# Edge ends by a one-hot product in every second group, sums of powers on TensorE, and new instruction lists

**Trace summary.** The page is one execution under the profiler, slowest core; times in us unless marked ns, Lnnn a source line. Parts: engine busy times, 40 slices in busy tenths (PEclk is TensorE's granted clock), DMA queues, the critical chain, the costliest instruction groups (busy, mean ns, idle before and its releaser), DMA issues.

```text
span 683.1 us, 9229 instructions
## 1 busy us (share of the span) xinstructions
PE 572.6 (84%) x2958; PEld 488.7 (72%) x2958; DVE 461.0 (67%) x1256; ACT 341.0 (50%) x805; POOL 226.6 (33%) x223
## 2 busy tenths in 40 slices
PE   3899599989999999978883898999999999475942
PEld 3668477958777999767762678898879987464731
DVE  6957893638547682679898596356464376796775
ACT  4784456553353772427572546645416444472313
POOL 3282365102463022323474234604530005413012
PEclk9899989989999999989898899999999999796866
DMA  8200000100010003102203104000000001203004
GB/s 253 86 1 1 0 1 5 38 4 9 1 31 1 1 12 113 62 1 62 63 1 123 63 1 123 1 1 1 1 0 1 2 1 55 69 1 123 1 0 123
DMA packets 28549, 24.60 MB, mean 36 GB/s; under 512 B 3786, under 2 KB 22730, under 8 KB 28500
## 3 DMA queue, kind: packets, MB, share of 16 engines
q1 hardware_dynamic: 27060, 19.25, 9.2%
q0 software_dynamic: 1440, 4.72, 2.3%
HBM read 15.58 MB, written 8.39 MB: 35 GB/s over the span
## 4 chain that ended last, share of the span: by engine, by line
PE 61%; DVE 24%; ACT 6%; POOL 4%; issue 3%; DMA 1%; SPq 0%; ACTq 0%; DVEq 0%; POOLq 0%
PE bank L1380 32%; PE bank L1687 12%; DVE stats L1191 6%; PE bank L1604 5%; PE bank L1603 4%; PE bank L1580 2%; PE bank L1590 2%; ACT XF L919 2%; PE bank L1660 2%; POOL small L636 2%; DVE XF L1284 1%; ACT ZH L687 1%; DVE XF L1243 1%; DVE XF L1238 1%; POOL ZL L613 1%
## 5 line engine op out<-in xcount | busy, mean ns | idle before, releaser
L613 POOL TENSOR_TENSOR ZL<-XF,ZH 128x512 fp32r<-128x512 f32 x64 | 82.7, 1326 | 150.8 <-ACT ZH L687 150.8
L636 POOL TENSOR_TENSOR small<-small,minus_half 128x8 f32<-128x8 f32 x32 | 54.9, 1716 | 201.7 <-DVE small L1184 201.7
L919 ACT ACTIVATE XF<-XF,small 128x128 f32<-128x128 f32 x128 | 52.1, 485 | 81.6 <-POOL small L638 54.4
L687 ACT ACTIVATE ZH<-bank 128x128 fp32r<-128x128 f32 (+1 forms) x112 | 35.3, 321 | 97.4 <-PE bank L1380 96.8
L1163 DVE TENSOR_TENSOR ZL<-bank,ZH 128x128 fp32r<-128x128 f32 (+1 forms) x112 | 37.9, 346 | 68.1 <-ACT XF L687 59.2
L1380 PE MATMUL bank<-QH,YR 128*128 128x384 f32 x256 | 75.9, 337 | 0.0
L1604 PE MATMUL bank<-ZL,BTH 128*128 128x512 f32 x192 | 71.3, 402 | 0.0
L1603 PE MATMUL bank<-ZH,BTH 128*128 128x512 f32 x144 | 58.4, 406 | 1.4 <-POOL ZL L613 1.1
L1191 DVE BATCH_NORM_STATS2 stats<-XF 128x6 f32<-128x128 f32 x256 | 55.9, 281 | 2.2
L1687 PE MATMUL bank<-ZH,RH 128*128 128x512 f32 x128 | 51.1, 399 | 2.2 <-POOL ZL L613 1.7
L1687 PE MATMUL bank<-ZH,RL 128*128 128x512 f32 x128 | 50.7, 396 | 0.0
(11 more groups left out here) (280 smaller groups left out, 1505.2 us busy)
## 6 DMA issues: line engine op xcount, KB each, us to landing
XF<-in_x SPq DMA_DIRECT2D x16, 256.0 KB, 4.1
XT<-in_xT SPq DMA_DIRECT2D x16, 256.0 KB, 3.7
x_rows<-XF SPq DMA_DIRECT2D x16, 256.0 KB, 2.4
out_x<-XF SPq DMA_DIRECT2D x16, 256.0 KB, 2.8
XF<-in_adj SPq DMA_DIRECT2D x4, 256.0 KB, 3.1
late<-in_L_gnn_W SPq DMA_DIRECT2D x1, 448.0 KB, 3.7
Z<-x_rows,ends_at POOLq DMA_INDIRECT x16, 3.6
Q<-in_L_gnn_w_neigh SPq DMA_DIRECT2D x2, 64.0 KB, 4.8
```

The lines of the kernel that those rows point to most:

```text
L613: g.tensor_tensor(lo, whole, raw(hi), ALU.subtract).then_inc(pool_done[s], 1)
L636: g.tensor_tensor(sm[:, 6, :], sm[:, 5, :], minus_half[:, :], ALU.pow).then_inc(pool_done[s], 1)
L687: return A.activation(out_, in_, ACT.Copy, **more)
L919: A.activation(to[s][:, a, b, :], src[s][:, a, b, :], ACT.Identity, bias=sm[:, 0, at_c:at_c + 1], scale=sm[:, 6, at_c:at_c + 1]).then_inc( ...
```

**Timings so far.**

- median of 3 runs: 685.09 us (684.54 to 687.49)
- profiled execution: 684.92 us, span 683.1 us
- mean granted TensorE clock: 0.93
- TensorE busy: 572.6 us, 84% of the span
- VectorE busy: 461.0 us, 67%
- ScalarE busy: 341.0 us, 50%
- GpSimd busy: 226.6 us, 33%
- chain that ended last: PE 61%, DVE 24%, ACT 6%, POOL 4%, issue 3%, DMA 1%

**Reference program.**

```python
def euler_step(h, _):                                   # L1, 8 times
    ax = jnp.einsum('nm,bmd->bnd', adj_mx, h)
    f = alph * 0.5 * (ax - h) + h @ w_eff - h + x0
    return (h + dt * f, None)

Qs = Xq[:, src]                                         # L3, E = 256 edges
Kt = Xq[:, dst]
e = jnp.einsum('behd,hd->beh', jax.nn.leaky_relu(Qs + Kt, LRELU_SLOPE), a)
e = e + jnp.log(A0[src, dst] + EPS)[None, :, None]
...                                                     # softmax over edges of one source
Vt = Xv[:, dst].transpose(1, 0, 2, 3)
Y = jax.ops.segment_sum(attn[..., None] * Vt, src, num_segments=n)
```

**Modification.** For groups 1 and 3 (stream 1) store, gather and sum of rows are replaced. A matrix HOT (nodes x 512) has, for each edge, the source plus destination one-hot in columns 0 to 255 and the destination one-hot in columns 256 to 511. ScalarE copies the normalised rows to a high part, VectorE subtracts for the low part, and TensorE multiplies both by HOT, which gives the transposed rows of the edge ends at once. Groups 0 and 2 keep the store and the gather.

In set-up, SV is computed by a recurrence in products and copies on TensorE and ScalarE (`w_sums`, with U = I - V); the scaling for `b_lo`, the scaling of the adjacency and the mean of the FC weights move from VectorE to ScalarE, some small operations to GpSimd. The lists of all engines are redrawn.

```diff
+            def w_sums(i):                                   # TensorE
+                k = EULER_STEPS - 1 - 2 * i
+                dt_ident = SV[:, EULER_STEPS - 1, :]
...
+                first, second = sum_bank[i][:, D:2 * D], sum_bank[i][:, 0:D]
+                if i == 3:
+                    last = products(second, [(U, SV[:, 1, :]), (dt_ident, VC[:, 1, :]), (ident[:, :], ident[:, :])])
+                else:
+                    products(first, [(U, SV[:, k, :]), (dt_ident, VC[:, k, :])])
+                    last = products(second, [(UU, SV[:, k, :]), (U_DT, VC[:, k, :]), (dt_ident, VC[:, k - 1, :])])
+                last.then_inc(w_pe_done, 1)
...
-            def w_sums():                                    # VectorE
...
-                for p in range(1, EULER_STEPS):
...
-                    for k in range(EULER_STEPS - p):
-                        v.scalar_tensor_tensor(SV[:, k, :], v_p, DT * comb(k + p, k), SV[:, k, :],
-                                               ALU.mult, ALU.add).then_inc(dve_chain, 1)
...
+            def w_hot():                                     # VectorE
...
+                for a in range(NB):
+                    node = node_cols[:, a:a + 1]
+                    link(v.tensor_scalar(HOT[:, a, E:2 * E], bank[0][3][:, E:2 * E], node, None, ALU.is_equal))
+                    v.scalar_tensor_tensor(HOT[:, a, 0:E], bank[0][3][:, 0:E], node, raw(HOT[:, a, E:2 * E]),
+                                           ALU.is_equal, ALU.add).then_inc(w_dve_done, 1)
...
             def x3(turn, s):                                 # VectorE
+                if s == 1:
+                    for a in range(NB):
+                        dv.wait_ge(x3_hi, turn * NB + a + 1)
+                        ins = v.tensor_tensor(ZL[s][:, a, :, :], X[s][:, a, :, :], raw(ZH[s][:, a, :, :]), ALU.subtract)
...
+            def x3(turn, s):                                 # ScalarE
+                for a in range(NB):
...
+                    copy(ZH[s][:, a, :, :], X[s][:, a, :, :]).then_inc(x3_hi, 1)
...
+            def by_ends(turn, s):                            # TensorE
...
+                for a in range(NB):
+                    pt.wait_ge(x3_hi, turn * NB + a + 1)
+                    for b in range(GB):
...
+                        T.matmul(bank[s][b][:, :], ZH[s][:, a, b, :], HOT[:, a, :], start=a == 0, stop=False)
+                for h in range(2):
+                    pt.wait_ge(dve_done[s], turn * len(dve_steps) + after(dve_steps, 0, "ends_sum", h))
+                    for b in range(GB):
+                        for a in range(2 * h, 2 * h + 2):
+                            last = T.matmul(bank[s][b][:, :], ZL[s][:, a, b, :], HOT[:, a, :], start=False,
+                                            stop=a == NB - 1)
...
             def gather(turn, s):
+                if s == 1:
+                    by_ends(turn, s)
+                    return
...
             "tensor":                                        # before, set-up and end
-                w.adj w.low w.chk w.v 0.neigh1 w.pw0 w.r2 w.pw1 0.conv1 w.pw2 w.r3 w.rt 0.pair2 0.neigh2 1.neigh1
-                0.step1 1.awake.7 0.t1 1.conv1 0.step2 w.end 0.tz.0 1.pair2 0.tz.1 0.lot.0 0.tz.2
...
-                3.t1 2.giant2 3.step2 3.tz.0 3.tz.1
-                3.lot.0 3.tz.2 2.t2 3.lot.1 3.tz.3 3.lot.2 3.lot.3 2.l2.0 2.l2.1 2.l2.2 3.giant1
-                2.l2.3 3.giant2 3.t2 3.l2.0 3.l2.1 3.l2.2 3.l2.3 2.gather 2.qv 2.score 2.spread
-                2.wout 3.gather 3.qv 2.scatter 3.score 3.spread 3.wout 3.scatter
+                w.adj w.low w.chk w.v w.pw0 0.neigh1 w.r2 0.conv1 w.pw1 w.pw2 w.s0 0.pair2 0.neigh2 w.s1 w.r3 w.s2
+                w.rt w.s3 0.step1 0.t1 1.neigh1 0.step2 1.awake.7 w.end 0.tz.0 1.conv1 0.tz.1
...
+                3.t1 2.giant2 3.step2 3.tz.0 2.t2 3.tz.1 2.l2.0 2.l2.1 3.lot.0 3.tz.2 2.l2.2 2.l2.3
+                3.lot.1 3.tz.3 3.lot.2 3.lot.3 3.giant1 2.gather 2.qv 2.score 3.giant2 2.spread
+                2.wout 3.t2 3.l2.0 3.l2.1 3.l2.2 3.l2.3 2.scatter 3.gather 3.qv 3.score 3.spread
+                3.wout 3.scatter
```

More of the change, by code:

```diff
@@ L1 @@
 from contextlib import ExitStack
+from functools import partial
 from math import comb
@@ L199, in build_program @@
         adj_rows = scratch("late", [EB, N])
+        at["late"] = regions["late"].shape[1] - N
+        by_end = scratch("late", [2 * EB, P])
+        HOT = twin("HOT", [VC, SV, FJV], F32R)[:, 0:NB * 2 * E].rearrange("p (a k) -> p a k", k=2 * E)
         src_col = col("src_col", 2 * EB).rearrange("p (e k) -> p e k", k=2)
         picked = col("picked", EB)
+        node_cols = col("node_cols", NB)
         FCN, CENTRE, V = FJV[:, 0, :], FJV[:, 1, :], FJV[:, 2, :]
-        a_col, d_col, fcb_col, alpha, tmp_a, tmp_b, tmp_c, mean_col, shift_col = (
-            col(x, n) for x, n in (("a", 1), ("d", 1), ("fcb", 1), ("alpha", NB), ("tmp_a", NB), ("tmp_b", NB),
+        a_col, d_col, fcb_col, c_pos, alpha, tmp_a, tmp_b, tmp_c, mean_col, shift_col = (
+            col(x, n) for x, n in (("a", 1), ("d", 1), ("fcb", 1), ("c_pos", NB), ("alpha", NB), ("tmp_a", NB), ("tmp_b", NB),
                                    ("tmp_c", NB), ("mean", 1), ("shift", 1)))
@@ L323, in build_program @@
         w_bank = bank[1]
+        sum_bank = [w_bank[1]] + [bank[0][bank_of("step1", i)] for i in range(1, 4)]
         def q_bank(i):
@@ L328, in build_program @@
         pool_chain, dve_chain = sem("pool_chain"), sem("dve_chain")
-        w_order = """adj low chk w0 lowt v rowsum lmat pw0 r2 pw1 pw2 r3 rt sums end l2sum weights soft edges one_hot
-            picked""".split()
+        w_order = """adj low chk w0 lowt v rowsum lmat u pw0 r2 pw1 pw2 s0 s1 r3 s2 rt s3 end l2sum weights soft edges one_hot
+            picked hot""".split()
         def w_numbered(steps):
@@ L339, in build_program @@
         w_dve_steps = w_numbered({
-            "adj": [("r_inv", 1), ("b_hi", NB)], "low": [("b_lo", NB), ("r_row", 1)], "chk": [("inexact", 1)],
-            "w0": [("w0", 1)], "v": [("w_by_d", 1), ("v", 1), ("centred", 1)],
+            "adj": [("r_inv", 1), ("b_hi", NB)], "low": [("rest", NB), ("r_row", 1)], "chk": [("inexact", 1)],
+            "w0": [("w0", 1)], "v": [("w_by_d", 1), ("v", 1)],
             "lmat": [("l_nat", NB), ("l_lo", NB)], "r2": [("l2", NB), ("l2_lo", NB)], "r3": [("l3", NB)],
-            "rt": [("r_lo", NB)], "pw0": [("v2", 1)], "pw1": [("v4", 1)], "pw2": [("v8", 1)], "sums": [("sums", 1)],
+            "rt": [("r_lo", NB)], "pw0": [("v2", 1)], "pw1": [("v4", 1)], "pw2": [("v8", 1)],
             "end": [("q_lo", LOTS)], "weights": [("l2_w", 1), ("g_lo", 1)], "soft": [("rowmax+recip", NB)],
             "edges": [("perm", 1), ("ends_row", 1), ("src_col", 1)], "one_hot": [("one_hot", 1)],
-            "picked": [("picked", 1), ("log_in", 1)]})
+            "picked": [("picked", 1), ("log_in", 1)], "hot": [("hot", NB)]})
         w_act_done = sem("w_act_done")
         w_act_steps = w_numbered({
-            "adj": [("b_t", NB)], "low": [("low_sum", NB)], "lowt": [("b_lo_t", NB)], "v": [("sigmoid", 1), ("w_t", 1)],
-            "rowsum": [("row_sum", NB)], "lmat": [("l_hi+l_scaled", NB)], "r2": [("l2_hi+l2_scaled", NB)],
-            "rt": [("r_hi", NB)], "pw0": [("c2", 2)], "pw1": [("c4", 2)], "pw2": [("c8", 4)], "end": [("q_t", LOTS)],
+            "adj": [("b_t", NB)], "low": [("b_lo", NB), ("low_sum", NB)], "lowt": [("b_lo_t", NB)], "v": [("sigmoid", 1), ("mean", 1), ("w_t", 1)],
+            "rowsum": [("row_sum", NB)], "lmat": [("l_off", NB), ("l_hi+l_scaled", NB)], "r2": [("l2_hi+l2_scaled", NB)],
+            "rt": [("r_hi", NB)], "pw0": [("c2", 2)], "pw1": [("c4", 2)], "pw2": [("c8", 4)],
+            **{f"s{i}": [(f"s{i}", 1)] for i in range(4)}, "end": [("q_t", LOTS)],
             "weights": [("g_hi", 1), ("w_out", 1), ("v_hi", 1)], "soft": [("nv1_t", 1), ("soft+t_sum", NB)],
@@ L357, in build_program @@
             "v": [("w_t", 1), ("w_eff", 1)], "r2": [("l2", NB)], "r3": [("l3", NB)], "rt": [("r_t", NB)],
-            "pw0": [("v2", 1)], "pw1": [("v4", 1)], "pw2": [("v8", 1)], "end": [("q_t", LOTS)],
-            "weights": [("l2_mean", 2), ("g_t", 1)], "soft": [("nv1_t", 1), ("logits", NB)],
-            "edges": [("ends_row", 1), ("src_col", 1)], "picked": [("picked", 1)]})
+            "pw0": [("v2", 1)], "pw1": [("v4", 1)], "pw2": [("v8", 1)], **{f"s{i}": [(f"s{i}", 1)] for i in range(4)},
@@ L361, in build_program @@
+            "end": [("q_t", LOTS)], "weights": [("l2_mean", 2), ("g_t", 1)], "soft": [("nv1_t", 1), ("logits", NB)],
+            "edges": [("ends_row", 1), ("src_col", 1)], "picked": [("picked", 1)],
+            "hot": [("ends_by_all", 1)]})
         w_pool_done = sem("w_pool_done")
-        w_pool_steps = numbered([("const", 1), ("r_diag", NB), ("sv", EULER_STEPS), ("l2_sum", 1), ("a_pad", 1),
+        w_pool_steps = numbered([("const", 1), ("r_diag", NB), ("u", 1), ("fcn", 1), ("l2_sum", 1), ("a_pad", 1),
@@ L378, in build_program @@
```

(145 more changed lines are left out.)

98 lines of the change are left out of this document (46 added, 52 removed).

**After the run.** About level: a run takes 0.26% more time than it did.

The changed kernel took 687.86 us (median of 10 runs, 686.76 to 688.66), the kernel before 686.25 us in runs beside it: a ratio of 1.0026, 95% interval 1.0015 to 1.0037. It is 0.3% slower where 3% less was forecast. The profiled execution took 687.96 us, its span is 686.1 us, and the granted clock was 0.95 on average against 0.93.

What follows compares the result with a forecast made beforehand. TensorE was taken to bound most of the middle, so gains come only where it waits: 5 - 3 (set-up) + 5 (edge ends) + 10 (end) + 2 (chain start) = 19 us off, giving 666 us, range 654 to 680.

Steps and rivals of the forecast that it cites:

- set-up: Sums leave VectorE, r3 and its transposes move into the Euler-step wait of 7.2 us: 5 us off, less about 3 us.
- the start of the chain: Start of the chain: 2 us off, put into the sum without further detail.
- the second group's edge ends: Store, gather and sum go; TensorE's 11.4 us wait for gathered rows, against 4 us of added products: 5 us off.
- the end: Third group's gather, scores, softmax move among the fourth's giant products, its output product into a 9.0 us wait: 10 us off.
- the middle of the kernel: Mostly bound by TensorE; the change can win only where TensorE stands still, in few places; redrawn lists given no term.
- The added products: Set-up: about 3 us of new products; one-hot products instead of transposes: 4 us more for each of two groups.
- The rival in the prediction: In-order engine stalls before an unready third-group product: two TensorE waits of 8 to 11 us, about 692 us; slower 0.07.

**Why the prediction was wrong.**

The forecast was 666 us, 19 us less: 2 from set-up and 2 from the start of the chain, 5 from the second group's edge ends, 10 from the end, and nothing for the middle of the kernel, where the lists were also redrawn. Measured: 1.6 us more, from medians of 687.86 and 686.25.

**The main cause.** The sum put the redrawn lists of the middle at nothing, without a reason; together with the small operations that prepare HOT they cost about 9 us and took back what the new end gives. With store and gather put back and the rest of the change kept, the kernel took 691.13 us; with the middle lists of before as well (and four small VectorE operations for HOT gone), 680.76 us. The ratios to the kernel before are 1.0071 (1.0041 to 1.0101) and 0.9937 (0.9915 to 0.9959), which is 1.3% of 686 us, some 9 us, give or take 2.5. Step by step: the new set-up and end bring the time to 0.9937, the redrawn middle to 1.0071, and the one-hot products in place of store and gather, which is the changed kernel, to 1.0026; that is 4 us gained, 9 lost and 3 gained again.

Not all of the 9 us is the order. TensorE waits 2.0 us once for the small operations, and in the trace of the slower of the two kernels the granted clock fell right behind that wait (0.50 from 201.9 to 205.3 us, an estimate of 1.6 us more, by the times of a product given below). So some 5 to 7 us are left to the order; no run parts the two.

The timelines, one execution each, say where it was lost. The work in each stretch is the same, but for HOT and the way of the edge ends (us):

| stretch | before | changed | gather back, new middle | gather back, old middle |
|---|---|---|---|---|
| first group's first giant product to its first L2 product | 46.6 | 53.7 | 55.6 | 46.6 |
| on to the end of the second group's L2 and the third group's first product | 112.7 | 116.8 | 116.4 | 112.5 |
| on to the third group's first Euler product | 45.6 | 46.1 | 45.5 | 46.0 |

How an order costs that much can be read in the first stretch, at the first group's second giant product. Before, it is followed by the second group's second Euler product and its first transposes, some 9 us, while VectorE, GpSimd and ScalarE normalise its result. Redrawn, those stand ahead of it and only one product of 6.5 us follows. VectorE's list, changed kernel (start us, us, engine, line; in brackets idle before):

```profile
220.31 0.69 DVE L1317 TENSOR_TENSOR XF<-bank,XF 128x512 f32<-128x512 f32 x1 [7.39 <-PE bank L1761]
...
228.26 1.12 DVE L1242 TENSOR_SCALAR XF<-XF,small 128x128 f32<-128x128 f32 x4
230.14 1.12 DVE L1242 TENSOR_SCALAR XF<-XF,small 128x128 f32<-128x128 f32 x4 [0.76 <-POOL small L662]
231.17 0.88 DVE L1196 TENSOR_TENSOR ZL<-bank,ZH 128x128 fp32r<-128x128 f32 x4
```

VectorE idles 7.4 us, then does the layer norm from 220 to 231, and only then the low parts (L1196) that TensorE's next transposes need. TensorE's waits from 195 to 260 us, changed kernel:

```profile
PE bank L1734 <- DVE ZL L1196: 3.9, 2, 2.8
PE bank L1569 <- DVE cols L1156: 2.0, 1, 2.0
```

and in the kernel before, same stretch:

```profile
PE bank L1687 <- POOL ZL L613: 1.7, 1, 1.7
PE bank L1660 <- DVE ZL L1163: 1.1, 1, 1.1
```

The wait isn't all. Right behind it TensorE's granted clock was 0.50, its level of 1.2 GHz, for 3.4 us, and the 24 transposes there took 4.4 us; before, with the clock at 1.00 from 195 to 260 us, 28 such took 3.6 us. The changed kernel's window (stretch, length, busy us of PE, PEld, DVE, ACT and POOL with their instructions, granted clock, DMA share, GB/s):

```profile
231.34:234.76 3.42, 3.25 (x16) 3.25 (x17) 1.95 (x6) 2.63 (x6) 0.00 (x0) 0.50 0.02 5
```

The two kernels with the gather back show how much of the price isn't waiting. Over the three stretches of the table, 217.6 us with the new middle lists and 205.2 with the old ones, TensorE stood still for 37.4 and 31.8 us and was busy for 180.2 and 173.4 us, with the same products. Of the busy time 22.1 and 13.3 us lay where the granted clock was 0.50. A product of 128x512 came every 0.43 us at that level and every 0.23 at 1.00 (kernel before, 22.62 to 23.05 and 24.30 to 24.53 us), so the lower clock is an estimate of 4 of the 12 us; nearly 6 are waits, and the rest isn't resolved.

In the second stretch it is a trade. Behind the second group's second giant product stands only the third group's first product, and VectorE treats that product's result first (L1254), then the normalisation (L1242), for which TensorE waits 5.5 us:

```profile
324.66 2.50 DVE L1248 TENSOR_TENSOR TL<-XT,TH 128x512 fp32r<-128x512 f32 x4
327.08 2.47 DVE L1254 TENSOR_TENSOR Y<-bank,r_row 128x512 f32<-128x512 f32 x4
329.48 6.07 DVE L1242 TENSOR_SCALAR XF<-XF,small 128x128 f32<-128x128 f32 x8
```

The order of before had waits in this stretch too, inside the second group's L2 and ahead of the first group's output product, and the redrawn one took both off:

```profile
PE bank L1380 <- ACT Z L687: 6.3, 1, 6.3
PE bank L1380 <- DVE Y L1350: 4.4, 1, 4.4
```

What is lost on balance is the 4 us of the table. Moving the normalisation ahead in VectorE's list alone left 686.88 us: a wait of 4.5 us came one stage later.

Why restoring the old middle order alone gained only 1.7 us (686.16 us) is shown as well: HOT's bank and VectorE's time are then needed between the giant products. The same kernel with HOT filled by GpSimd from another matrix, at the same products, took 679.74 us; in ratios 0.9923 against 1.0001, about 5 us for building HOT at that place. The first stretch of the table took 54.2 us in the one and 47.2 in the other. In the redrawn order building HOT shows no price: that stretch took 53.7 us with it and 55.6 us without, where the lower clock named above fell into it.

**The added products (forecast 11 us, measured 18).** The one-hot products took 12 us more than the transposes that they replace (forecast 8), the products for the sums 4.8 us (forecast 3), and 1.2 us for HOT weren't in the sum. Together that is TensorE's additional busy time, 590.9 against 572.6 us.

**The edge ends of the second group (forecast 5 us, came to nothing).** The step took TensorE's wait of 11.4 us for gathered rows as the gather's price. It is a wait beside a longer one: TensorE needs the third group's normalised rows right after, as the last row of the table says, where products in place of the gather gain nothing. Chain of the changed kernel in that place:

```profile
379.84 0.88 DVE stats L1224 x4
381.76 2.05 POOL small L662
385.15 0.91 ACT XF L965 x3
391.52 0.70 DVE TL L1196
392.35 3.09 PE bank L1422 x24
```

No gather is left here, and the layer norm of the third group has taken its place. The new products run into it as well; VectorE's low part (L1344) stands behind the third group's sums. The second 16 took 6.4 us and not 3.8, most of it at a granted clock of 0.50 (381.5 to 388.4 us):

```profile
375.14 3.83 PE L1794 MATMUL bank<-HOT,ZH 128*128 128x512 f32 x16
383.05 6.37 PE L1799 MATMUL bank<-HOT,ZL 128*128 128x512 f32 x16 [4.08 <-DVE ZL L1344]
```

From the last neighbour product to the first Euler product of the third group the timeline gives 23.0 us with the gather (364.95 to 387.95) and 23.5 us with the products (375.30 to 398.80). And over the whole kernel, with the old middle lists, it is 680.76 us with the gather against 679.74 us with the products and no HOT to build.

**Set-up and start (forecast 2 us each, came to 0.3 together).** The sums on VectorE went, and the wait of 7.2 us in the Euler step fell to 2.7. But the start came later and not earlier, and for its 2 us the prediction had given no reason: the first group's first product began at 23.4 us instead of 20.3, the first product for the powers of R at 33.84 instead of 30.49, with the scalings now in ScalarE's list, over which the chain runs there; the products for the sums took 4.8 us (1.38, 1.28, 1.28 and 0.83). When the product behind the softmax of the node vectors began, both kernels stood at the same place, 149.24 us changed and 149.54 before. The kernel with the new end took 681.74 us with the old set-up and 680.76 us with the new one: ratios 0.9935 and 0.9937.

**The end (forecast 10 us, measured 8).** Right in kind, a little large. From the end of the last group's second Euler product to the end of the span the time fell from 173.0 us (510.1 to 683.1) to 164.7 us (521.4 to 686.1). The order alone, in the kernel before, gave 4.5 us (681.74), since the last group then waits 7.0 us for its gathered rows; here, where no other group's work is left to cover it, replacing the gather does pay: from the last L2 product to the end of the last group's query and value products the timelines of the two kernels with the old middle lists and the new end give 28.2 us with the gather (615.4 to 643.6) and 25.6 us with the products (616.8 to 642.4); the changed kernel's gives 25.6 too. The new order also brought a wait of 8.2 us, which the sum left out: the third group's scatter needs a low part that VectorE's list puts behind the last group's L2. That this is what kept the gain short of 10 us wasn't tested.

**The rival in the prediction**, two waits of 8 to 11 us from an in-order list and a time of 692 us, was nearest to what happened, and its chance, 0.07, was put too low; one such wait came, the 8.2 us before the third group's scatter, though in the last stretch and not in the full one; in the full one the waits were smaller, there were more of them, and they stood before transposes of the first and second group. The flaw in the sum was to cost the places that TensorE waited at before, and to leave out every place where the new lists took away the work that had covered a layer norm, with the lower clock behind it.

**What to carry to other kernels.**

When lists of in-order engines are redrawn, price each layer norm (here 9 us from the last group's giant products to its transposes, before the change) against the TensorE work that the new list leaves between; a full stretch of before says nothing about it. Look at the granted clock behind each new wait as well: here the slower products added to the waits. A wait for a DMA is worth only what is left when the next wait behind it is taken off: the gather was worth nothing in the middle, where another group's layer norm ended at the same time, and some 3 us at the end. A set-up tensor such as HOT has a price that depends on whose PSUM bank and whose VectorE time it takes.

**What was not expected of the hardware.**

Some of VectorE's small operations of the layer norm took 1.1 to 1.3 us instead of 0.16 to 0.17 while GpSimd worked on 128x512 tiles. Changed kernel, VectorE, then GpSimd in the same stretch:

```profile
316.90 1.11 DVE L1207 TENSOR_TENSOR small<-stats 128x8 f32<-128x8 f32 x1
317.93 0.16 DVE L1208 TENSOR_TENSOR small<-stats 128x8 f32<-128x8 f32 x1
318.01 1.26 DVE L1209 TENSOR_TENSOR small<-stats 128x8 f32<-128x8 f32 x1
...
323.82 0.17 DVE L1207 TENSOR_TENSOR small<-stats 128x8 f32<-128x8 f32 x1
```

```profile
315.45 5.04 POOL L639 TENSOR_TENSOR ZL<-XF,ZH 128x512 fp32r<-128x512 f32 x4 [3.04 <-ACT ZH L713]
```

The operation took 1.11 us inside GpSimd's stretch and 0.17 us behind it. The Trainium skill, page "SBUF — State Buffer", section "SBUF: two separate sides", says that VectorE and GpSimd share one port pair by an exclusive lock, which a VectorE operation with two inputs from SBUF asks for while GpSimd reads SBUF, and which is held for a whole instruction. The trace agrees in that some of these operations took about one more microsecond (1.26 us a GpSimd operation, by 5.04 for four) and others none; no run here took GpSimd's work away to show it.
